# Expert results added in HBM tile by tile, instead of stored and added to the shared sums at the end

## The chip, the cores and the metric

The kernel runs on one core of a Trainium2 chip. A time is the device time of one execution in microseconds. Its engines are TensorE (PE, with its weight loads PEld), VectorE (DVE), ScalarE (ACT), GpSimd (POOL) and SyncE (SP), each with its own queue of instructions, and 16 DMA engines that all queues share. SyncE and GpSimd issue the transfers spoken of here; in this kernel those that scatter by index or add on the way are GpSimd's.

## The reference

One decoder layer over 32 sequences of 128 tokens with 256 channels, in float32: self attention, cross attention and a feed forward block, each with a residual and followed by a layer norm. The block at stake is the last:

```python
h2 = rmsnorm(X, norm2_w).reshape(B * S, d)
probs = softmax(h2 @ router_w)
topw, topi = top_k(probs, 2)            # two of eight experts for a token
combine = one_hot(topi) weighted by softmax(topw)
shared = swiglu(h2, sh_gate, sh_up, sh_down)
eout = silu(h2 @ e_gate[e]) * (h2 @ e_up[e]) @ e_down[e]      # for each expert e
out = layernorm(x + X + shared + sum over e of eout * combine)
```

(`x + X`: the block's own residual and the layer's.)

## The kernel before, in words

`phase_a` does the two attentions and the feed forward block's own attention, pair of sequences by pair (16 pairs of 256 tokens). For each pair it leaves two things in HBM: `h2`, the input of the experts, and the residual sum (`store_sum`, into `scratch["sum"]`, laid out partition by partition).

`phase_b` works in 56 units of up to 256 tokens. Units 0 to 12 are the shared expert on pairs 0 to 12 (`BEFORE` = 13); their results go into `acc`, a [128, 32, 256] tile that stays in SBUF. Meanwhile the routing is computed and GpSimd scatters each token's `h2` row, twice, into slots in HBM that are sorted by expert; two more columns of a slot row hold the row number to which the result goes (`place`) and the weight. Units 13 to 52 are 40 tiles of slots, 31 full ones (256 slots) and 9 halves (128); after four full ones the order is three full and one half by turns. Units 53 to 55 are the shared expert on pairs 13 to 15.

For a tile SyncE loads the slots (`load_slots`, two units ahead; `slot_meta` is a ring of `METAS` buffers for the two columns) and the 1.5 MB of the expert's weights (`load_expert`, one tile ahead, three sets). ScalarE and VectorE split them in a high and a low part. TensorE does gate, up and down. ScalarE multiplies the result by the weight into `y_rows` (`weigh_tile`, three buffers). GpSimd scatters `y_rows` by row number, 128 rows of 1 KB an instruction, two for a full tile and one for a half, 71 in all.

Before the change, each of a token's two results has a row of its own in `scratch["results"]`: the first choice in the first 4096 rows, the second in the next 4096; empty slots go to spare rows behind these. So no two scatters touch the same row, and they wait for nothing but `y_rows`. After every second tile GpSimd adds the residual sums of one pair to `acc` (13 times); the sums of the last three pairs are loaded by SyncE. When all scatters have landed, GpSimd adds first and second results to `acc`, in five groups of pairs (`TOTALS`: pairs 0-1, 13-15, 2-4, 5-8, 9-12), ten accumulating transfers, where the second of a group waits for the first of it.

The end, on each engine: VectorE's `read_down` adds the last three units' products to `acc` when their group is there, the first of them (pair 13) after the last unit's products, then `moments` of each pair in turn (`finish`, pairs 0 and 1 after pair 13). TensorE's last down product waits for the `read_down` of pair 13, whose PSUM buffer it takes. GpSimd does `root` for two pairs at a time, in its queue behind all the adds. ScalarE's `normalize` does the two rows of a pair after that, SyncE stores the pair.

## Time and profile before

| | us |
|---|---|
| three runs | 1161.53, 1163.83, 1164.55 |
| median | 1163.83 |
| profiled execution | 1161.53 |
| its span, first to last instruction | 1159.7 |

| engine | busy us | share of the span |
|---|---|---|
| PE | 1058.7 | 91% |
| PEld | 992.6 | 86% |
| DVE | 802.2 | 69% |
| ACT | 639.8 | 55% |
| POOL | 421.1 | 36% |

| transfers of the change | count | KB each | us from issue to landing |
|---|---|---|---|
| `results_scratch<-kept_late` (scatter) | 71 | 128 | not shown |
| `acc<-sum_scratch`, GpSimd | 13 | 256 | not shown |
| `acc<-sum_scratch`, SyncE | 1 | 768 | not shown |
| `acc<-results_scratch` | 2 | 512 | 6.6 |
| `acc<-results_scratch` | 4 | 768 | 10.4 |
| `acc<-results_scratch` | 4 | 1024 | 13.7 |

The shares are means over stages that differ, so they don't say what a stage waits for; the windows do. In the profile `kept_late` is `y_rows`, `kept_weights` holds the slot rows and SiLU's results, and a transfer's idle time is that of the queue that issues it. "DMA share" is the mean busy share of the 16 DMA engines, and GB/s what they moved.

### The profile page before, as it was taken

How to read it: one execution, taken by the hardware profiler on the slowest of the kernel's cores; microseconds unless marked ns; L12 is line 12 of the kernel's file. 1: busy time of each engine (PE TensorE's matmuls, PEld its weight loads, DVE VectorE, ACT ScalarE, POOL GpSimd, SP SyncE). 2: the span in 40 equal slices, each digit the busy share in tenths (PEclk: the TensorE clock that was granted, in tenths of full speed). 3: DMA queues.
4: the chain of work that ended last, by engine and by line, in shares of the span. 5: the costliest groups of instructions: out<-in, count | busy, mean ns of one | idle time of the engine just before them, and what ended most of it. 6: DMA issues, size and time to landing. Idle time of an engine off the chain costs nothing. (4 is left out here: it accounts for less than half of the span.)

```text
span 1159.7 us, 32282 instructions
## 1 busy us (share of the span) xinstructions
PE 1058.7 (91%) x12782; PEld 992.6 (86%) x12782; DVE 802.2 (69%) x1387; ACT 639.8 (55%) x1337; POOL 421.1 (36%) x484
## 2 busy tenths in 40 slices
PE   3789999999999999999867988999999999999960
PEld 2678898999888999899756978999999999999960
DVE  1668778777778777887547523477788788888534
ACT  1244555556555655566634222367777778778515
POOL 4243333344443334434210576302323323322324
PEclk8999999999999999999986978999999999999985
DMA  7585454544554443440215422337888888776098
GB/s 210 99 194 108 90 110 93 120 113 82 130 111 93 111 104 71 81 75 30 92 38 167 169 92 87 129 113 247 270 270 270 280 285 260 274 268 228 33 196 239
DMA packets 288165, 174.90 MB, mean 151 GB/s; under 512 B 220016, under 2 KB 254448, under 8 KB 286928
## 3 DMA queue, kind: packets, MB, share of 16 engines
q1 hardware_dynamic: 276640, 140.79, 44.3%
q0 software_dynamic: 9792, 29.57, 9.5%
q10 hardware_dynamic: 1584, 2.49, 0.6%
q8 instruction: 102, 1.67, 0.6%
q14 instruction: 47, 0.39, 0.1%
HBM read 129.87 MB, written 52.30 MB: 157 GB/s over the span
## 5 line engine op out<-in xcount | busy, mean ns | idle before, releaser
L1775 POOL DMA_INDIRECT results_scratch<-kept_late,slot_meta x71 | 87.1, 1227 | 258.2 <-ACT kept_late L1385 247.3
L1620 DVE TENSOR_TENSOR prod<-kept_weights,up 128x512 f32<-128x512 f32 (+1 forms) x112 | 71.7, 641 | 78.2 <-PE up L1267 27.0
L684 ACT ACTIVATE p3t<-psum 128x512 f32<-128x512 f32 x128 | 68.8, 595 | 89.3 <-PE psum L533 89.3
L1360 ACT ACTIVATE kept_weights<-gate 128x512 f32<-128x512 f32 (+1 forms) x112 | 62.5, 558 | 56.9 <-PE gate L1267 33.4
L1343 ACT ACTIVATE we_hi<-w_raw 128x1024 fp32r<-128x1024 f32 x81 | 85.7, 1059 | 5.7 <-PE down L1289 5.7
L1367 ACT ACTIVATE act_hi<-prod 128x512 fp32r<-128x512 f32 x94 | 59.3, 631 | 51.0 <-DVE prod L1620 37.5
L855 DVE TENSOR_REDUCE max<-psum 128x16 f32<-128x2048 f32 x32 | 73.3, 2292 | 18.2 <-PE psum L519 18.2
L374 PE MATMUL psum<-kept_room,x_hi 128*128 128x512 f32 (+1 forms) x256 | 62.4, 367 | 18.3 <-POOL x_lo L931 18.3
L1629 DVE TENSOR_TENSOR act_lo<-prod,act_hi 128x512 fp32r<-128x512 f32 x94 | 64.5, 686 | 11.9 <-ACT act_hi L1367 9.1
L935 POOL TENSOR_TENSOR ctx_lo<-ctx_t,ctx_hi 128x512 fp32r<-128x512 f32 x16 | 20.6, 1287 | 137.6 <-ACT ctx_hi L594 137.6
L1351 ACT ACTIVATE tok_hi<-turned,norm 128x256 fp32r<-128x256 f32 (+1 forms) x112 | 45.1, 455 | 40.2 <-PE turned L1244 26.0
L374 PEld LDWEIGHTS psum<-kept_room,x_hi 128*128 128x128 f32 x256 | 42.2, 197 | 25.8 <-issue 21.4
L878 DVE RECIPROCAL rden<-psum 128x256 f32<-128x256 f32 x32 | 56.2, 1757 | 10.1 <-PE psum L546 10.1
L1609 DVE SCALAR_TENSOR_TENSOR tok_lo<-turned,norm,tok_hi 128x256 fp32r<-128x256 f32 (+1 forms) x112 | 46.6, 457 | 20.5 <-ACT tok_hi L1351 12.3
L1757 POOL DMA_INDIRECT slots_scratch<-h_rows,slot_index x56 | 54.6, 976 | 16.7 <-issue 15.0
L1602 DVE TENSOR_TENSOR we_lo_place<-w_raw,we_hi 128x1024 fp32r<-128x1024 f32 x42 | 51.3, 1222 | 12.3 <-ACT we_hi L1343 10.0
L1602 DVE TENSOR_TENSOR we_lo<-w_raw,we_hi 128x1024 fp32r<-128x1024 f32 x39 | 47.6, 1220 | 9.3 <-ACT we_hi L1343 7.4
L1267 PE MATMUL gate<-tok_hi,we_hi 128*128 128x256 f32 x248 | 51.1, 287 | 0.0
L1267 PE MATMUL up<-tok_lo,we_hi 128*128 128x256 f32 x248 | 49.9, 283 | 0.0
L1267 PE MATMUL gate<-tok_lo,we_hi 128*128 128x256 f32 x248 | 49.8, 282 | 0.0
L1267 PE MATMUL up<-tok_hi,we_hi 128*128 128x256 f32 x248 | 49.8, 282 | 0.0
L1385 ACT ACTIVATE kept_late<-down,slot_meta 128x256 f32<-128x256 f32 x71 | 30.2, 471 | 33.8 <-PE down L1289 33.8
(314 smaller groups left out, 3403.9 us busy)
## 6 DMA issues: line engine op xcount, KB each, us to landing
w_raw<-in_w_gate SPq DMA_DIRECT2D x27, 512.0 KB
w_raw<-in_w_up SPq DMA_DIRECT2D x27, 512.0 KB
w_raw<-in_w_down SPq DMA_DIRECT2D x27, 512.0 KB
slots_scratch<-in_empty SPq DMA_DIRECT2D x35, 258.0 KB, 3.8
kept_weights<-slots_scratch SPq DMA_DIRECT2D x31, 258.0 KB
raw_gate<-in_w_gate SPq DMA_DIRECT2D x13, 512.0 KB
h_rows<-in_w_up SPq DMA_DIRECT2D x13, 512.0 KB
h_rows<-in_w_down SPq DMA_DIRECT2D x13, 512.0 KB
```

The lines of the kernel that those rows point to most:

```text
L374: mm = pe.matmul(dst, x(dk), y(dk), start=(n == 1), stop=(n == 3 * DK))
L684: act.activation(p3t[:, a, 4 * j:4 * j + 4, :], bank[f"s3t_{a}"][:, 512 * j:512 * (j + 1)].rearrange("p (h n) -> p h n", h=4), ACT.Exp)\
L855: half_step(dve.tensor_reduce(max3[:, a, :], bank[f"s3_{a}"].rearrange("p (h n) -> p h n", h=H), AX.X, ALU.max, negate=True))
L878: half_step(dve.reciprocal(rden3[:, a, :], bank[f"pv3_{a}"][:, DK * S:2 * DK * S]))
L1267: mm = pe.matmul(bank[:, fi * UT:(fi + 1) * UT], wp[:, kind, dk * DFF + f * P:dk * DFF + (f + 1) * P], hp[:, n % 2, dk, :], start=(m == 0) ...
L1343: act.activation(w_hi[:, kind, :], raw_of(use)[kind], ACT.Copy).then_inc(w_hi_done, 1)
L1360: act.activation(used(silu[:, h, :], n), used(gate[h][:, :], n), ACT.Silu).then_inc(silu_done, 1)
L1367: act.activation(act_hi[:, n % 2, h * FH:(h + 1) * FH, :], prod[:, h, :].rearrange("p (f n) -> p f n", f=FH), ACT.Copy).then_inc(act_hi_do ...
L1602: dve.tensor_tensor(w_lo[:, kind, :], raw_of(use)[kind], w_hi[:, kind, :].bitcast(F32), ALU.subtract).then_inc(w_lo_done, 1)
L1620: dve.tensor_tensor(used(prod[:, h, :], n), used(silu[:, h, :], n), used(up[h][:, :], n), ALU.mult).then_inc(prod_done, 1)
L1629: dve.tensor_tensor(act_lo[:, n % 2, h * FH:(h + 1) * FH, :], prod[:, h, :].rearrange("p (f n) -> p f n", f=FH), act_hi[:, n % 2, h * FH:( ...
L1775: pool.indirect_dma_start(out=scratch["results"], out_offset=bass.IndirectOffsetOnAxis(ap=slot_meta[:, i % METAS, j, 0:1].bitcast(I32), ax ...
```

## The change

The two rows of a token become one. `scratch["total"]` takes the residual sums from `store_sum`, and each tile's scatter adds its rows to it in HBM (`compute_op=ALU.add`). Two tiles can hold the same token, so before it issues a tile's adds GpSimd waits until those of the tile before have landed (`y_added`). At the end the totals are read once: SyncE loads the group of pairs 13 to 15, GpSimd adds the other four groups to `acc`. The adds of residual sums between the tiles are gone, and `slot_meta` is a ring of 6, whose reuse also waits for the adds.

```diff
--- before.py
+++ after.py
@@ -49,7 +49,7 @@
 GB = 4
 GROUPS = B // GB
 ROW = D + 2
-METAS = 9
+METAS = 6
 RAW_FROM = 12
 SECOND_FROM = 2
 KINDS = ("w_gate", "w_up", "w_down")
@@ -336,7 +336,7 @@
                             sp.dma_start(dst[DH * i:DH * (i + 1), :, DH * i:DH * (i + 1)], blocks[i]).then_inc(done[job], 16)
                     elif job == "store_sum":
                         after(sp, "sum", pair)
-                        sp.dma_start(scratch["sum"][:, rows, :], x2_x3[:, :, :]).then_inc(done[job], 16)
+                        sp.dma_start(scratch["total"][0:P * B, :].rearrange("(p b) d -> p b d", p=P)[:, rows, :], x2_x3[:, :, :]).then_inc(done[job], 16)
                     elif job == "store_h2":
                         after(sp, "norm_h2", pair)
                         sp.dma_start(scratch["h2"][:, rows, :], h2_in[:, :, :]).then_inc(done[job], 16)
@@ -1014,14 +1014,14 @@
         act_hi = sb("act_hi", [P, 2, FT, UT], F32R)
         act_lo = sb("act_lo", [P, 2, FT, UT], F32R)
         y_rows = kept["late"][:, :].rearrange("p (i j d) -> p i j d", i=3, j=2)
-        place = sb("place", [P, 2, B], I32)
+        place = sb("place", [P, B], I32)
 
         slot_meta = sb("slot_meta", [P, METAS, 2, ROW - D])
 
         raw_gate = sb("raw_gate", [P, WC])
-        passed = h_rows[:, :, :].rearrange("p b d -> p (b d)")[:, RAW_FROM * ROW:RAW_FROM * ROW + 2 * WC]
+        sent = h_rows[:, :, :].rearrange("p b d -> p (b d)")[:, RAW_FROM * ROW:RAW_FROM * ROW + 2 * WC]
         raws = [[w_raw[:, 1, k, :] for k in range(3)], [w_raw[:, 0, k, :] for k in range(3)],
-                [raw_gate[:, :], passed[:, 0:WC], passed[:, WC:2 * WC]]]
+                [raw_gate[:, :], sent[:, 0:WC], sent[:, WC:2 * WC]]]
 
         ident, norm2, logit = kept["ident"], kept["norm2"], kept["logit"]
         tri = sb("tri", [P, P])
@@ -1071,9 +1071,7 @@
         gate_up_ready, silu_done, prod_done = sem("gate_up_ready"), sem("silu_done"), sem("prod_done")
         act_hi_done, act_lo_done = sem("act_hi_done"), sem("act_lo_done")
         down_ready, down_read = sem("down_ready"), sem("down_read")
-
-        sent = [sem(f"sent{i}") for i in range(3)]
-        sums_added = sem("sums_added")
+        y_added = sem("y_added")
         route, route_max, route_exp, ratio_ready, ratio_exp = (
             sem(n) for n in ("route", "route_max", "route_exp", "ratio_ready", "ratio_exp"))
         chosen_done, ranked, rank_read, index_done, table_done = (
@@ -1124,7 +1122,7 @@
         def up_at(k):
             return 2 * k + 2
 
-        first_results, second_results = (scratch["results"][i * P * B:(i + 1) * P * B, :].rearrange("(p b) d -> p b d", p=P) for i in range(2))
+        totals = scratch["total"][0:P * B, :].rearrange("(p b) d -> p b d", p=P)
 
         def parts_of(n):
 
@@ -1142,9 +1140,9 @@
 
             return sum(is_half(k) for k in range(FIRST_TILE, n + 1))
 
-        def sent_upto(i):
-
-            return 16 * sum(parts_of(FIRST_TILE + k) for k in range(i % 3, i, 3))
+        def added_upto(i):
+
+            return sum(parts_of(FIRST_TILE + k) for k in range(i))
 
         def used(b, n):
 
@@ -1168,7 +1166,7 @@
             def _(sp):
                 sp.dma_start(consts, t["route"]).then_inc(loaded, 16)
                 sp.dma_start(tri[:, :], t["tri"]).then_inc(loaded, 16)
-                sp.dma_start(place[:, :, :].rearrange("p i b -> p (i b)"), t["place"]).then_inc(loaded, 16)
+                sp.dma_start(place[:, :], t["place"]).then_inc(loaded, 16)
 
                 def load_rows(g):
                     b = slice(g * GB, (g + 1) * GB)
@@ -1194,8 +1192,8 @@
                     if i >= 2:
                         sp.wait_ge(turned_done, FIRST_TILE + i - 1)
                     if i >= METAS:
-
-                        sp.wait_ge(down_read, FIRST_TILE + i - METAS + 3 + 1)
+                        sp.wait_ge(down_read, FIRST_TILE + i - METAS + 1)
+                        sp.wait_ge(y_added, 16 * added_upto(i - METAS + 1))
                     parts = parts_of(FIRST_TILE + i)
                     sp.dma_start(slot_rows[:, i % 2, 0:parts, :], tile_rows("slots", i)).then_inc(rows_loaded[i % 2], 16)
                     sp.dma_start(slot_meta[:, i % METAS, 0:parts, :], tile_rows("slots", i)[:, :, D:ROW]).then_inc(rows_loaded[i % 2], 16)
@@ -1212,13 +1210,16 @@
                 load_expert(2)
                 for i in range(2, TILES):
                     load_slots(i)
-                    if i == METAS:
-
-                        sp.dma_start(acc[:, 2 * BEFORE:B, :], scratch["sum"][:, 2 * BEFORE:B, :]).then_inc(loaded, 16)
                     if i + 1 < TILES:
                         sp.wait_ge(w_lo_done, split_count(FIRST_TILE + i - 2, 2))
                         load_expert(i + 1)
 
+
+                sp.wait_ge(y_added, 16 * added_upto(TILES))
+                sp.wait_ge(w_lo_done, split_count(AFTER_TILES - 1, 2))
+
+                b = slice(2 * BEFORE, B)
+                sp.dma_start(acc[:, b, :], totals[:, b, :]).then_inc(total_loaded[total_of[BEFORE]], 16)
                 for pair in range(PAIRS):
                     sp.wait_ge(norm_done, pair + 1)
                     sp.dma_start(out[:, 2 * pair:2 * pair + 2, :], acc[:, 2 * pair:2 * pair + 2, :]).then_inc(out_stored, 16)
@@ -1379,7 +1380,7 @@
                     if i == 0:
                         act.wait_ge(down_read, FIRST_TILE)
                     if i >= 3:
-                        act.wait_ge(sent[i % 3], sent_upto(i))
+                        act.wait_ge(y_added, 16 * added_upto(i - 2))
                     act.wait_ge(rows_loaded[i % 2], 32 * (i // 2 + 1))
                     for j in range(parts_of(n)):
                         ins = act.activation(y_rows[:, i % 3, j, :], down[n % 2][:, j * D:(j + 1) * D], ACT.Copy,
@@ -1637,12 +1638,12 @@
                         dve.tensor_copy(pair, src).then_inc(down_read, 1)
                     else:
                         dve.wait_ge(down_read, n)
-                        dve.wait_ge(total_loaded[total_of[pair_of(n)]], 32)
+                        dve.wait_ge(total_loaded[total_of[pair_of(n)]], 16)
                         dve.tensor_tensor(pair, src, pair, ALU.add).then_inc(down_read, 1)
 
                 def moments(pair):
                     if pair < FIRST_TILE:
-                        dve.wait_ge(total_loaded[total_of[pair]], 32)
+                        dve.wait_ge(total_loaded[total_of[pair]], 16)
                     else:
                         dve.wait_ge(down_read, pair + TILES + 1)
                     for n in range(2 * pair, 2 * pair + 2):
@@ -1738,8 +1739,8 @@
                 pool.memset(ones[:, :], 1.0).then_inc(ones_b_set, 1)
                 pool.memset(half_power[:, :], -0.5).then_inc(pool_set, 1)
                 pool.wait_ge(loaded, 16 * 3)
-                pool.tensor_copy(kept["rows"][:, :, D].bitcast(I32), place[:, 0, 0:GB]).then_inc(pool_set, 1)
-                pool.tensor_copy(h_rows[:, :, D].bitcast(I32), place[:, 0, GB:B]).then_inc(pool_set, 1)
+                pool.tensor_copy(kept["rows"][:, :, D].bitcast(I32), place[:, 0:GB]).then_inc(pool_set, 1)
+                pool.tensor_copy(h_rows[:, :, D].bitcast(I32), place[:, GB:B]).then_inc(pool_set, 1)
                 pool.wait_ge(pool_set, 3)
                 pool.wait_ge(index_done, 1)
 
@@ -1748,9 +1749,8 @@
                     b = slice(g * GB, (g + 1) * GB)
                     if which == 1:
                         pool.wait_ge(scattered[g % 2], 16 * GB * (g // 2 + 1))
-                        pool.tensor_copy(rows_of(b)[:, :, D].bitcast(I32), place[:, 1, b]).then_inc(pool_set, 1)
                     pool.tensor_copy(rows_of(b)[:, :, D + 1], rows[f"w{which + 1}"][:, b]).then_inc(pool_set, 1)
-                    pool.wait_ge(pool_set, 4 + k + sum(w for _, w in SENDS[:k + 1]))
+                    pool.wait_ge(pool_set, 4 + k)
 
                 def scatter(g, which):
                     for b in range(g * GB, (g + 1) * GB):
@@ -1767,39 +1767,26 @@
                     weights_of_choice(g, which, k)
                     scatter(g, which)
 
-                def send_tile(i):
+                def add_tile(i):
 
                     pool.wait_ge(down_read, FIRST_TILE + i + 1)
                     pool.wait_ge(rows_loaded[i % 2], 32 * (i // 2 + 1))
+                    if i > 0:
+                        pool.wait_ge(y_added, 16 * added_upto(i))
                     for j in range(parts_of(FIRST_TILE + i)):
                         pool.indirect_dma_start(
-                            out=scratch["results"], out_offset=bass.IndirectOffsetOnAxis(ap=slot_meta[:, i % METAS, j, 0:1].bitcast(I32), axis=0),
-                            in_=y_rows[:, i % 3, j, :], in_offset=None).then_inc(sent[i % 3], 16)
+                            out=scratch["total"], out_offset=bass.IndirectOffsetOnAxis(ap=slot_meta[:, i % METAS, j, 0:1].bitcast(I32), axis=0),
+                            in_=y_rows[:, i % 3, j, :], in_offset=None, compute_op=ALU.add).then_inc(y_added, 16)
 
                 for i in range(TILES):
-                    send_tile(i)
-
-                    if i % 2 == 1 and i // 2 < BEFORE:
-                        b = slice(i // 2 * 2, i // 2 * 2 + 2)
-                        pool.dma_start(acc[:, b, :], scratch["sum"][:, b, :], accum_op=ALU.add).then_inc(sums_added, 16)
-                for i in range(3):
-                    pool.wait_ge(sent[i], sent_upto(TILES + (i - TILES) % 3))
-                pool.wait_ge(sums_added, 16 * BEFORE)
-                pool.wait_ge(loaded, 16 * 4)
-
-                def add_results(which, g):
-                    b = slice(2 * TOTALS[g][0], 2 * TOTALS[g][-1] + 2)
-                    if which == 1:
-                        pool.wait_ge(total_loaded[g], 16)
-                    pool.dma_start(acc[:, b, :], (first_results, second_results)[which][:, b, :], accum_op=ALU.add).then_inc(total_loaded[g], 16)
-
-
-                add_results(0, 0)
-                add_results(0, 1)
-                for g in range(len(TOTALS)):
-                    add_results(1, g)
-                    if g + 2 < len(TOTALS):
-                        add_results(0, g + 2)
+                    add_tile(i)
+
+                pool.wait_ge(y_added, 16 * added_upto(TILES))
+                for g, pairs in enumerate(TOTALS):
+                    if pairs[0] < FIRST_TILE:
+                        b = slice(2 * pairs[0], 2 * pairs[-1] + 2)
+                        pool.wait_ge(down_read, pairs[-1] + 1)
+                        pool.dma_start(acc[:, b, :], totals[:, b, :], accum_op=ALU.add).then_inc(total_loaded[g], 16)
 
                 def root(pair):
 
@@ -1824,9 +1811,7 @@
         "v1": nc.dram_tensor("v1_scratch", (B * S, D), F32, kind="Internal").ap(),
         "h2": nc.dram_tensor("h2_scratch", (P, B, D), F32, kind="Internal").ap(),
         "slots": nc.dram_tensor("slots_scratch", (ROWS, ROW), F32, kind="Internal").ap(),
-        "sum": nc.dram_tensor("sum_scratch", (P, B, D), F32, kind="Internal").ap(),
-
-        "results": nc.dram_tensor("results_scratch", (2 * B * S + ROWS, D), F32, kind="Internal").ap(),
+        "total": nc.dram_tensor("total_scratch", (B * S + ROWS, D), F32, kind="Internal").ap(),
     }
     with ExitStack() as ctx:
         def sem(name):
@@ -1900,8 +1885,8 @@
         "head_mask": np.stack([p // DH % 2 == 0, p // DH % 2 == 1, (p // DH % 2 == 1) / DH, (p // DH % 2 == 0) / DH], 1).astype(np.float32),
         "tri": (p[:, None] < p).astype(np.float32),
         "route": route_constants(),
-        "empty": (np.eye(1, ROW, D, dtype=np.int32) * (2 * B * S + np.arange(ROWS, dtype=np.int32))[:, None]).view(np.float32),
-        "place": (B * np.arange(P)[:, None] + np.arange(B) + B * S * np.arange(2)[:, None, None]).transpose(1, 0, 2).reshape(P, -1).astype(np.int32),
+        "empty": (np.eye(1, ROW, D, dtype=np.int32) * (B * S + np.arange(ROWS, dtype=np.int32))[:, None]).view(np.float32),
+        "place": (B * np.arange(P)[:, None] + np.arange(B)).astype(np.int32),
         "wqk1": rows(np.concatenate([by_channel(a("L0_attn_Wq")), by_channel(a("L0_attn_Wk"))]).T),
         "wv1": rows(a("L0_attn_Wv").T), "wo1": rows(a("L0_attn_Wo").T),
         "wq3": rows(a("L0_ffn_wq")), "wk3": rows(a("L0_ffn_wk")),
```

## Rows read from the trace of the kernel before

**Rows 1.** Windows of loop, adds, end: length, busy by engine, clock, DMA share, GB/s.
```profile
784.00:1098.00 314.00, 314.00 (x2649) 314.00 (x2649) 247.54 (x336) 238.76 (x406) 99.24 (x84) 1.00 0.75 246
1100.00:1136.00 36.00, 21.74 (x161) 21.27 (x159) 13.43 (x34) 5.79 (x11) 8.03 (x9) 0.80 0.97 190
1136.00:1160.00 24.00, 0.00 (x0) 0.00 (x0) 9.97 (x44) 15.93 (x32) 14.01 (x33) 0.50 0.79 241
```

**Rows 2.** The chain that ended last, from 1090: start us, us, what.
```profile
1095.32 5.06 DMA results_scratch<-kept_late,slot_meta x2
...
1100.67 5.73 DMA acc<-results_scratch
...
1136.51 8.45 DMA acc<-results_scratch
...
1146.11 0.23 POOL neg_mean L1808
...
1148.03 6.00 ACT acc L1393 x12
```

**Rows 3.** Timeline of GpSimd in the expert loop: start us, us, what [idle before].
```profile
785.69 1.50 POOL L1775 DMA_INDIRECT results_scratch<-kept_late,slot_meta  x1 [0.30 <-issue]
...
852.52 1.01 POOL L1775 DMA_INDIRECT results_scratch<-kept_late,slot_meta  x1 [5.15 <-ACT kept_late L1385]
853.83 1.45 POOL L1775 DMA_INDIRECT results_scratch<-kept_late,slot_meta  x1 [0.30 <-issue]
861.34 0.96 POOL L1775 DMA_INDIRECT results_scratch<-kept_late,slot_meta  x1 [6.05 <-ACT kept_late L1385]
...
871.19 1.46 POOL L1775 DMA_INDIRECT results_scratch<-kept_late,slot_meta  x1 [0.30 <-issue]
877.13 1.27 POOL L1775 DMA_INDIRECT results_scratch<-kept_late,slot_meta  x1 [4.49 <-ACT kept_late L1385]
...
884.54 1.01 POOL L1775 DMA_INDIRECT results_scratch<-kept_late,slot_meta  x1 [5.15 <-ACT kept_late L1385]
```

**Rows 4.** Timeline of GpSimd around the last tile and the first adds.
```profile
1095.32 0.96 POOL L1775 DMA_INDIRECT results_scratch<-kept_late,slot_meta  x1 [0.31 <-issue]
1097.75 1.19 POOL L1775 DMA_INDIRECT results_scratch<-kept_late,slot_meta  x1 [1.47 <-DMA results_scratch<-kept_late,slot_meta]
1100.67 1.89 POOL L1794 DMA_DIRECT2D acc<-results_scratch  x2 [1.74 <-DMA results_scratch<-kept_late,slot_meta]
```

**Rows 5.** Windows: weights alone, one plain scatter, the first adds, the last adds.
```profile
859.00:860.00 1.00, 1.00 (x11) 1.00 (x10) 1.00 (x2) 0.00 (x0) 0.00 (x0) 1.00 1.01 373
1099.00:1100.00 1.00, 1.00 (x11) 1.00 (x10) 0.36 (x1) 0.61 (x1) 0.00 (x0) 1.00 0.37 131
1102.00:1106.00 4.00, 4.00 (x36) 4.00 (x35) 0.55 (x2) 2.07 (x4) 0.56 (x1) 1.00 0.98 157
1130.00:1136.00 6.00, 0.00 (x0) 0.00 (x0) 2.77 (x12) 0.00 (x0) 0.00 (x0) 0.67 1.04 216
```

**Rows 6.** Timeline of SyncE's queue: the load of tile 6's slots.
```profile
798.47 0.38 SPq L1200 DMA_DIRECT2D kept_weights<-slots_scratch  x1
```

**Rows 7.** Timeline of VectorE at the end.
```profile
1114.88 0.69 DVE L1629 TENSOR_TENSOR act_lo<-prod,act_hi 128x512 fp32r<-128x512 f32 x1 [0.70 <-ACT act_hi L1367]
1121.70 0.69 DVE L1641 TENSOR_TENSOR acc<-down,acc 128x512 f32<-128x512 f32 x1 [6.12 <-DMA acc<-results_scratch]
...
1146.86 0.72 DVE L1649 BATCH_NORM_STATS2 stats_b<-acc 128x6 f32<-128x256 f32 x2
...
1147.78 0.72 DVE L1649 BATCH_NORM_STATS2 stats_b<-acc 128x6 f32<-128x256 f32 x2
```

**Rows 8.** Timelines of TensorE and ScalarE at the end.
```profile
1122.54 1.19 PE L1289 MATMUL down<-ws_hi,act_hi 128*128 128x256 f32 x4 [6.26 <-DVE acc L1641]
...
1148.03 7.96 ACT L1393 ACTIVATE acc<-acc,shift,rstd_b 128x256 f32<-128x256 f32 x16 [0.67 <-POOL shift L1813]
```

**Rows 9.** The chain that ended last, from 760: one unit's down product.
```profile
765.23 2.87 PE down L1289 x24
```

## The prediction

> **What bounds the kernel now.** I read the stage windows first, then the chain of waits, then GpSimd's queue in the expert loop and at the end, then VectorE and ScalarE at the end. Through the expert loop TensorE is busy in all 314 us at full clock while the DMA engines are at 0.75 [rows 1]: there the time is TensorE's, and nothing on GpSimd can shorten it. From 1100 to 1136 it turns round: the DMA share is 0.97, TensorE is busy for 21.7 of 36 us, and after that not at all [rows 1]. The chain of the end is almost only transfers `acc<-results_scratch`: they start at 1100.67, the last one lands at 1136.51 + 8.45 = 1144.96, and behind it come one pair's moments, a root and ScalarE's normalization [rows 2]. So two things decide: whether the new serial adds stay hidden under the loop, and how early the ends of the adds let VectorE and ScalarE begin.
>
> **The loop: what is added.** 71 plain scatters become 71 scatters that add in HBM, and before tile i's adds GpSimd waits until those of tile i-1 have landed. Queued behind that wait are only GpSimd's later adds. ScalarE would wait for them at `weigh_tile` (three buffers, as now), SyncE at `load_slots` (six `slot_meta` buffers), and behind SyncE's wait stand the weight loads.
> Room for it: four tiles (full, full, full, half) take from 852.52 to 884.54, 32.0 us [rows 3]. In them the issues of a full tile take 2.77 us (852.52 to 853.83 + 1.45), three times, and those of the half tile 1.27: 9.6 us. With 0.23 us to wake each time, 21.5 us remain, **5.4 us a tile** for the landing L, counted from the end of the issue to the semaphore. Single gaps are 6.06 us (855.28 to 861.34) and, the tightest, 4.48 us (872.65 to 877.13) [rows 3].
> What L is, no row shows, so bounds: below, the plain scatter of the last tile, issued until 1098.94, landed at 1095.32 + 5.06 = 1100.38, gives 1.44 us [rows 2, 4]. Above, the first 512 KB accumulating transfer: issued to about 1101.6, landed at 1106.4, 4.8 us [rows 2, 4]. That one moves 512 KB where a full tile adds 256 KB. At the 157 GB/s of that stretch [rows 5] the missing 262 kB are worth 1.7 us, so I take **L = 3.1 us** on idle DMA engines. Where weights flow at the same time the tile gets perhaps half the rate, 256 KB at 157 GB/s once more, 1.7 us: L = 4.8. Both are under 5.4. The tight gap may be missed by 0.3 us, and the next ones give it back. So the chain costs 0 in the loop, hidden under TensorE. Without that cover it would be 40 landings, 40 x 3.1 = 124 us.
> The Trainium skill, DMA: Bandwidth & Descriptors, section Anatomy of one DMA, fits 2.0 us plus the bytes at 436 GB/s to a transfer of GpSimd: 3.2 us for the 512 KB that took 4.8 here, so the row is above it by half; for a full tile's 256 KB it would give 2.6 us, and the sum would be the same.
> The waits behind it: the slots of tile 6 are loaded at 798.47, tile 0's second add has been issued by 787.19 [rows 3, 6]. That leaves 11.3 us for a landing of 3 to 5, so SyncE isn't held: 0. ScalarE's wait is another two tiles further off: 0.
>
> **The loop: DMA time.** Removed: 13 adds of 256 KB into `acc` and one load of 768 KB. 3.4 MB at the 210 GB/s of the accumulating stretch (216 at a share of 1.04) are 16 us of all engines, and the load 2. Added: the scatters move 9.3 MB. Plain, 131 KB cost 0.37 us of all engines, 26 us in all; at 210 GB/s they cost 44, so +18 [rows 5]. The balance is 0. If adding in HBM went at half of that rate, it would be +44 us on 314, a share of 0.89 instead of 0.75: still hidden. The sum store of the first phase only changes its address, `place` gets smaller, and the small `place` copies drop out of GpSimd's first scatters, which are done long before the first tile needs them: 0 each, under TensorE.
>
> **The end: what goes.** Before: 2 x 4.2 MB of results are added to `acc`, ten transfers. After: one read of the sums, 4.2 MB, of which 3.4 MB are adds on GpSimd's queue and 0.8 MB (pairs 13 to 15) a plain load on SyncE's.
> Start. Tile 38's adds are issued by 1096.28 as now, landed at 1099.4 (L = 3.1). Tile 39's single add is issued by 1100.8 and landed at 1103.9. The first add into `acc` starts at 1104.2, **3.5 us later** than the 1100.67 of before [rows 2, 4].
> Transfers. First bytes 1.3 us on, as before; 3.4 MB at 210 GB/s are 16.2 us, 1 more because the first 4 us go at 157, 0.8 MB of plain load at 373 GB/s are 2.1 [rows 5], then 1 for landing: the last group is there at about 1125.8, or 1126.8 when the first output stores cut in, against 1144.96. The plain load shares the engines with the first adds and lands near 1110.
> Who waits now. VectorE ends the last unit's products at 1115.57, where it waited until 1121.70 for the sums of pair 13 [rows 7]. With these there at 1110 it goes on at once. TensorE's last down product, which started at 1122.54 behind that [rows 8], starts at 1116.3 and takes 2.9 us at full clock [rows 9], to 1119.2. VectorE does the moments of pairs 0 and 1 (one pair 0.92 us, 1146.86 to 1147.78 [rows 7]) till 1118.1, adds pairs 14 and 15, and has from 1120.0 on 14 pairs before it: 12.9 us, to 1132.9. It reaches group 4 (pairs 9 to 12) after seven pairs, at 1126.4: just as it lands. A root of two pairs takes 1.9 us (1146.11 to 1148.03 [rows 2]). GpSimd is free for it from 1108, where it sat behind its adds until 1137.
> ScalarE. 16 normalizations of 128x256 take 7.96 us [rows 8], so 32 take 16, which is 2.0 for two pairs against VectorE's 1.84: ScalarE is the slowest of the three and ends last. It begins at 1120.0 with pairs 0 and 1, must wait for 2 and 3 until 1120.0 + 1.84 + 1.9 = 1123.8, and then works 14 pairs through, 14.0 us, to 1137.8. Before, its last group began at 1148.03 and ended at 1156.0; the span ended at 1159.7, 3.7 us on, for the last store. So the span ends at 1141.5.
>
> **The sum.** 1159.7 - 1141.5 = 18.2 us less. The profiled execution took 1161.5 (1.8 outside its span), so 1143.3 by it. The median of the three runs is 2.3 above that execution: **1145.6 us**, 0.984 of before. The bounds of L give little here: with 1.4 at the end the sums start 3.4 us earlier, but ScalarE's order holds the end, and only the 2.0 us it may be starved at 1122 can be had; with 4.8 they start 3.4 later and VectorE waits for group 4 about that long, +3.4. Own range 1143 to 1150.
>
> **Rivals.**
> (a) *The chain of adds becomes the bound.* Place: GpSimd's wait before each tile. Condition: L above 5.4 us in the mean of a tile. Price: 40 x (L - 5.4) less the 6 us that the buffers lend (11.3 - 5.4). At L = 7 that is 58 us, and the time is 1204; it eats the whole gain from L = 6.0. For it speaks that for a part of each tile weights fill the engines at 373 GB/s and a share of 1.01 [rows 5], that 1 KB rows are the smallest pieces the adds have had, and that L is nowhere shown. Against it, that even 512 KB landed in 4.8.
> The Trainium skill, DMA: Bandwidth & Descriptors, section Latency and other measured facts, puts an HBM access at 0.2 us in the mean and 2 us at high load. An estimate by it, with the read of the old row and the write both at 2 us on top of a plain landing, comes to 5.4 us: the edge of this rival, and at the mean figure no cost. No row here shows an add in HBM under load.
> A middle case of it: L of 5.6 to 5.9 costs 2 to 14 us, and leaves 1148 to 1160.
> (b) *The adds start or run late at the end.* If the landing takes 5 us twice, or the outputs (4.2 MB) take the engines from the last group, group 4 arrives at 1131 or later; each us beyond 1126.4 is paid in full. Up to 8 us: 1147 to 1154. For it speaks that the margin is nothing, against it that the group is only a quarter of the sums.
> (c) *The gain is off the path.* If TensorE's three last units set the end, nothing is won: 1164. Against it: TensorE itself waited 6 us for the adds and idles from 1128 on.
> (d) *Weights come late.* If HBM adds took three times the engine time of mine (+88 us), the loop's share would pass 1.0 and TensorE would starve: slower by 10 us or more, 1155 to 1175.
>
> **Chances.** Forecast 0.60; (b) 0.16; (a) 0.17, of it 0.05 the middle case; (c) 0.02; (d) 0.05. A difference under 0.3% (3.5 us) is about what a measurement here can't tell from none. Faster takes the forecast, (b), the middle case and a little of (d): 0.81. Slower takes 0.12 of (a) and 0.03 of (d): 0.15. Same: 0.04. Range: from 1141 (ScalarE never starved, and 2 us of spread) to 1156, which leaves out about 2 in 10, the slow end of (a) and (d).
>
> **What the profile after should show.** No stretch of the loop with TensorE idle, and its length unchanged at about 313 us; GpSimd's waits there ended by ScalarE, not by a transfer (a transfer would mean (a), and SyncE's slot loads would then slip too). The last tile's add about 2 to 3 us later; four accumulating transfers, the last landing near 1126; VectorE's add of pair 13 without a wait; ScalarE busy without gaps from 1124 to 1138 and last on the chain. Wrong would make it: a landing above 5.4 us, or a rate of HBM adds far below 210 GB/s.

## The result, and the profile after

The changed kernel takes **1183.4 us** in the median of four runs (1180.2 to 1185.9), against 1164.0 for the kernel before: the ratio is **1.017**, with a 95% interval of 1.014 to 1.020. It is slower; 1145.6 was forecast, in a range of 1141 to 1156. The profiled execution took 1180.7 us, its span is 1178.9, 19.2 more than the span before.

The first view is the windows (length, busy by engine, granted clock, DMA share, GB/s), which answer to the loop's row of [rows 1].

```profile
784.00:850.00 66.00, 66.00 (x559) 66.00 (x559) 52.22 (x70) 50.18 (x84) 23.62 (x14) 1.00 0.81 235
850.00:950.00 100.00, 94.75 (x791) 93.72 (x790) 74.91 (x102) 71.82 (x123) 31.07 (x18) 1.00 0.76 218
950.00:1050.00 100.00, 87.75 (x707) 85.49 (x706) 69.37 (x94) 65.56 (x111) 32.89 (x19) 0.98 0.76 221
1050.00:1098.00 48.00, 44.64 (x360) 44.02 (x359) 33.24 (x45) 32.62 (x55) 16.06 (x10) 0.96 0.76 221
...
1110.00:1140.00 30.00, 29.83 (x249) 29.42 (x249) 16.06 (x27) 15.26 (x31) 14.17 (x9) 1.00 0.35 41
```

Up to 850 the loop is as before, TensorE without a gap. From 850 on it loses 5, 12 and 3 us in three stretches, and in two of them the mean granted clock is 0.98 and 0.96. From 1110 to 1140 the weights are through (41 GB/s), TensorE does its last units, and beside it the chain of adds still goes on. The costs of the chain are in the group of GpSimd's adds, and in GpSimd's and ScalarE's waits in the loop (us in total, times, longest).

```profile
L1777 POOL DMA_INDIRECT total_scratch<-kept_late,slot_meta x71 | 123.4, 1738 | 278.4 <-DMA total_scratch<-kept_late,slot_meta 133.7 <-ACT kept_late L1386 100.2 <-DMA slot_meta<-slots_scratch 26.1
```

```profile
POOL total_scratch L1777 <- DMA total_scratch<-kept_late,slot_meta: 115.7, 20, 8.6
POOL total_scratch L1777 <- ACT kept_late L1386: 100.2, 9, 46.5
ACT kept_late L1386 <- DMA total_scratch<-kept_late,slot_meta: 32.1, 12, 4.4
POOL total_scratch L1777 <- DMA slot_meta<-slots_scratch: 26.1, 4, 7.3
```

The last column of the group's first part is the price of one issue: **1738 ns**, where the plain scatter had 1227. And up to 1100, 24 of the waits before a tile's adds now end with a transfer, after 5.9 us in the mean (141.8 in 24). (The slots' semaphore is one that GpSimd waits on too, but the value it asks for is reached when the tile's own slots have landed, and TensorE and ScalarE have waited for that before GpSimd's turn comes; so I read the row that names `slot_meta` as the wait for adds as well.) Before, 39 ended with ScalarE and none with a transfer in that stretch but the last. ScalarE itself waited 32 us for its result buffers. SyncE's waits:

```profile
SPq L1196 <- DMA total_scratch<-kept_late,slot_meta: 170.1, 28, 9.1
SPq L1185 <- DVE we_lo L1603: 18.2, 4, 5.0
```

L1196 is the new wait for landed adds ahead of `load_slots`. It was hit 28 times, and it was forecast at 0. What follows from it shows where three views are laid side by side: GpSimd's timeline, SyncE's, and the windows of one us.

```profile
796.95 1.56 POOL L1777 DMA_INDIRECT total_scratch<-kept_late,slot_meta  x1 [0.30 <-issue]
805.57 1.67 POOL L1777 DMA_INDIRECT total_scratch<-kept_late,slot_meta  x1 [7.05 <-DMA slot_meta<-slots_scratch]
...
867.89 1.94 POOL L1777 DMA_INDIRECT total_scratch<-kept_late,slot_meta  x1 [0.30 <-issue]
876.07 2.00 POOL L1777 DMA_INDIRECT total_scratch<-kept_late,slot_meta  x1 [6.25 <-DMA total_scratch<-kept_late,slot_meta]
878.38 2.03 POOL L1777 DMA_INDIRECT total_scratch<-kept_late,slot_meta  x1 [0.30 <-issue]
886.26 1.56 POOL L1777 DMA_INDIRECT total_scratch<-kept_late,slot_meta  x1 [5.86 <-DMA total_scratch<-kept_late,slot_meta]
```

```profile
875.39 0.38 SPq L1198 DMA_DIRECT2D kept_weights<-slots_scratch  x1
...
877.05 0.36 SPq L1187 DMA_DIRECT2D w_raw<-in_w_gate  x1
...
877.97 0.38 SPq L1187 DMA_DIRECT2D w_raw<-in_w_down  x1
```

```profile
880.00:881.00 1.00, 1.00 (x11) 1.00 (x10) 1.00 (x2) 1.00 (x2) 0.40 (x1) 1.00 1.06 422
...
882.00:883.00 1.00, 1.00 (x11) 1.00 (x10) 0.55 (x2) 1.00 (x3) 0.00 (x0) 1.00 1.10 349
883.00:884.00 1.00, 1.00 (x11) 1.00 (x10) 1.00 (x3) 0.34 (x1) 0.00 (x0) 1.00 1.10 293
884.00:885.00 1.00, 1.00 (x10) 1.00 (x9) 1.00 (x2) 0.00 (x0) 0.00 (x0) 1.00 0.29 40
885.00:886.00 1.00, 1.00 (x11) 1.00 (x10) 0.46 (x1) 0.42 (x2) 0.00 (x0) 1.00 0.00 0
```

An add has landed at 875.38. In the same moment SyncE is let go, loads slots (875.39), and from 877.05 the 1.5 MB of the next weights; GpSimd issues the next adds at 876.07 and 878.38. So they share the engines with the whole burst. The share is over 1.0 until 884 and 0.29 after it; the adds land at about 885.57 (the next issue starts at 886.26, 0.69 after). That is **5.2 us** from the end of the issue at 880.41, and the round begins again. The first landing with weights about, long before SyncE was held, was no shorter: issued until 798.51, landed at 804.88, 6.4 us.

The end, in the chain that ended last (it answers to [rows 2]):

```profile
1139.44 3.89 DMA total_scratch<-kept_late,slot_meta
...
1145.34 20.07 DMA acc<-total_scratch
...
1168.47 6.00 ACT acc L1394 x12
```

The last add lands at 1139.44 + 3.89 = 1143.33, **43.0 us** later than the last scatter before (1100.38, [rows 2]). From there the span needs 35.6 us; before, it needed 59.3. So 43.0 were lost and 23.7 won: 19.3, the whole difference between the spans (19.2).

### The profile page after: what moved, and what is told of

It reads as the page before. It is cut to its first block and busy times, and to the rows that moved or that the text cites. A ratio compares the mean times of both kernels' runs of the same rounds, so it can differ in the third digit from the quotient of the medians.

```text
span 1178.9 us, 32258 instructions
## 1 busy us (share of the span) xinstructions
PE 1065.1 (90%) x12782; PEld 995.9 (84%) x12782; DVE 802.4 (68%) x1387; ACT 640.3 (54%) x1337; POOL 437.2 (37%) x457
## 5 line engine op out<-in xcount | busy, mean ns | idle before, releaser
L1777 POOL DMA_INDIRECT total_scratch<-kept_late,slot_meta x71 | 123.4, 1738 | 278.4 <-DMA total_scratch<-kept_late,slot_meta 133.7
L1368 ACT ACTIVATE act_hi<-prod 128x512 fp32r<-128x512 f32 x94 | 59.3, 631 | 54.4 <-DVE prod L1621 48.1
```

Of the source, the lines that this page charges most:

```text
L1368: act.activation(act_hi[:, n % 2, h * FH:(h + 1) * FH, :], prod[:, h, :].rearrange("p (f n) -> p f n", f=FH), ACT.Copy).then_inc(act_hi_do ...
L1777: pool.indirect_dma_start(out=scratch["total"], out_offset=bass.IndirectOffsetOnAxis(ap=slot_meta[:, i % METAS, j, 0:1].bitcast(I32), axis=0),
```

## The experiments

Three theories were tried. W: the weights that flow at the same time make a landing long. A: the addition itself is what is slow. R: the small `slot_meta` ring ties SyncE to the adds. Ratios are to the kernel before, on the same chip.

**The wait alone, on plain scatters** (kernel before):

```diff
+                    if i > 0:
+                        pool.wait_ge(sent[(i - 1) % 3], sent_upto(i - 1) + 16 * parts_of(FIRST_TILE + i - 1))
```

> The kernel before, with one wait more: GpSimd issues a tile's plain scatters only when those of the tile before have landed. Theory W (the weights that flow at the same time make a landing long, whatever is landed): landings of 5 us and more as in the changed kernel, the chain of 40 is full or nearly so, GpSimd's waits in the loop end with a transfer, 1168 to 1195 us. Theory A (it is the addition in HBM that is slow to land): plain rows land in some 2 to 3 us, the wait is hidden, 1164 us, within 3.

Measured: 1166.3 us, ratio 1.002 (1.0005 to 1.004). GpSimd's waits in the loop:

```profile
POOL results_scratch L1777 <- DMA slot_meta<-slots_scratch: 121.2, 22, 7.1
POOL results_scratch L1777 <- ACT kept_late L1385: 92.9, 9, 49.4
POOL results_scratch L1777 <- DMA results_scratch<-kept_late,slot_meta: 37.7, 8, 5.6
```

```profile
869.56 1.15 POOL L1777 DMA_INDIRECT results_scratch<-kept_late,slot_meta  x1 [0.30 <-issue]
870.71 1.01 POOL L1786 DMA_DIRECT2D acc<-sum_scratch  x1
877.72 1.00 POOL L1777 DMA_INDIRECT results_scratch<-kept_late,slot_meta  x1 [6.01 <-DMA slot_meta<-slots_scratch]
```

The time is that of theory A, the trace that of W: 30 waits end with a transfer, and a plain scatter issued until 870.71 has landed by about 877, 6 us later. The time for W missed because plain scatters are issued 0.5 us faster each than adding ones, which leaves room for just such a landing; the run with plain scatters below bears that out. So landings are long without any addition, but that alone costs next to nothing.

**The adds and the short end without the order** (kernel before; a token's second result keeps its own row and isn't read at the end):

```diff
-            in_=y_rows[:, i % 3, j, :], in_offset=None).then_inc(sent[i % 3], 16)
+            in_=y_rows[:, i % 3, j, :], in_offset=None, compute_op=ALU.add).then_inc(sent[i % 3], 16)
...
-                add_results(0, 0)
-                add_results(0, 1)
-                for g in range(len(TOTALS)):
-                    add_results(1, g)
...
+                for g, pairs in enumerate(TOTALS):
+                    if pairs[0] < FIRST_TILE:
+                        pool.dma_start(acc[:, b, :], first_results[:, b, :], accum_op=ALU.add)...
```

> The changed kernel's adds and its short end without the order between tiles: a token's two results go to rows of their own again, so no add waits for another, and the end reads the first rows only. Left out: the second choice's result of each token. Theory W and my forecast of the end: with the chain gone nothing else costs, 1145 us, within 4, TensorE busy throughout the loop. Theory A: the adds load the DMA engines or GpSimd enough to hold the loop, 1155 us or more.

Measured: 1143.7 us, ratio 0.984 (0.981 to 0.986), span 1141.5. The group of adds in GpSimd, and ScalarE at the end:

```profile
L1777 POOL DMA_INDIRECT results_scratch<-kept_late,slot_meta x71 | 113.2, 1594 | 247.9 <-ACT kept_late L1387 238.4 <-issue 9.5
```

```profile
1121.30 2.07 ACT L1395 ACTIVATE acc<-acc,shift,rstd_b 128x256 f32<-128x256 f32 x4 [5.24 <-POOL shift L1800]
1125.24 13.86 ACT L1395 ACTIVATE acc<-acc,shift,rstd_b 128x256 f32<-128x256 f32 x28 [1.87 <-POOL shift L1800]
```

TensorE is busy in all 314 us of the loop, at a DMA share of 0.82 (0.75 before). An adding scatter costs GpSimd 1594 ns even where it waits for nothing. ScalarE does two pairs at 1121.3, waits, and works the other 14 through from 1125.2 to 1139.1, as forecast with 1120.0, 1123.8 and 1137.8. Its last result is 1.3 us later than forecast (1139.1), and the last store needs 2.4 us behind it instead of 3.7 (span 1141.5), so the exact hit of the span owes 1.3 us to luck. The end was right in its steps; without the order it would have been the whole story.

**Little weight traffic** (changed kernel; from the fourth expert tile on, only the first eighth of each weight buffer is loaded, the rest keeps old weights):

```diff
+                        part = slice(0, WC if i < 3 else WC // 8)
-                        sp.dma_start(raws[i % 3][k], t[n][bass.ds(e, 1), :, :]...
+                        sp.dma_start(raws[i % 3][k][:, part], t[n][bass.ds(e, 1), :, part]...
```

> The changed kernel, with each load of an expert's weights from the fourth on cut to its first eighth (the rest of the buffer keeps old weights, so the result is another one). Theory W: the adds land in 2.2 to 3 us as they do at the end of the changed kernel, the chain is hidden, 1140 to 1148 us. Theory A: landings stay at 5 us and more, 1175 us or more.

Measured: 1144.6 us, ratio 0.984 (0.982 to 0.987). Every wait, the ring of six and the additions are still there. GpSimd's waits:

```profile
POOL total_scratch L1778 <- ACT kept_late L1387: 219.7, 35, 48.3
```

35 of 40 end with ScalarE again, and SyncE waited for adds once, 0.4 us. That is theory W: without the traffic beside it the chain doesn't overflow.

**A ring of nine** (changed kernel):

```diff
-METAS = 6
+METAS = 9
```

> The changed kernel with nine slot_meta buffers instead of six, so SyncE's slot and weight loads are held by landed adds three tiles later. Theory R (the small ring couples SyncE to the adds and so sends every burst of weights together with the next adds): most of TensorE's stalls go and landings get shorter, 1150 to 1165 us. Theory W alone: the chain of landings is the bound and only its buffers grow, ScalarE's three result buffers hold next, 1175 to 1184 us.

Measured: 1159.5 us, ratio 0.996 (0.994 to 0.998), so 2% under the changed kernel. SyncE's waits and the last of the chain:

```profile
SPq L1185 <- DVE we_lo_place L1603: 81.2, 18, 5.7
SPq L1185 <- DVE we_lo L1603: 78.8, 18, 8.1
...
SPq L1198 <- PE turned L1245: 18.6, 18, 1.5
```

```profile
1118.48 3.67 DMA total_scratch<-kept_late,slot_meta
...
1124.15 20.09 DMA acc<-total_scratch
```

SyncE no longer waits for adds at all, TensorE loses 2 us of the loop instead of 21. The last add still lands at 1122.15, 21.8 us behind the plain scatters of before, and 35.6 us later the span ends, as in the changed kernel. So R is real: it makes 24 of the 40 us by which the changed kernel is slower than the run without the order. The other 16 are still there with nine buffers. (By the profiles the ring takes 27.2 us off the chain, but in this run the chain starts 6.1 us later than in the changed kernel, at 791.90 instead of 785.84.)

**The chain with plain scatters** (changed kernel; the additions are left out, a row keeps the last result written):

```diff
-  in_offset=None, compute_op=ALU.add).then_inc(y_added, 16)
+  in_offset=None).then_inc(y_added, 16)
```

> The changed kernel with its scatters plain instead of adding; the waits between tiles, the ring of six and the short end stay. Left out: the additions, so a row keeps the last result written to it. By what the first four runs showed (plain scatters under the weights landed as late as adding ones, but are issued in 1.2 us instead of 1.6 and wake sooner): the chain shortens by some 0.4 to 0.5 us an issue, 71 of them, 30 us, which is more than the ring's coupling costs, and the time is 1145 to 1160 us. If the coupling by the ring alone makes the stalls, it stays above 1175.

Measured: 1147.6 us, ratio 0.985 (0.982 to 0.987). The group of scatters in GpSimd:

```profile
L1777 POOL DMA_INDIRECT total_scratch<-kept_late,slot_meta x71 | 85.0, 1197 | 274.3 <-DMA slot_meta<-slots_scratch 119.9 <-ACT kept_late L1386 83.6 <-DMA total_scratch<-kept_late,slot_meta 53.9
```

The order, the ring of six and all weights are there, and the chain fits: 1197 ns an issue instead of 1738. Over 71 that is 38 us less, and the last landing came 42 us sooner. The landings stayed long: up to 1100, 31 waits end with a transfer, after 5.6 us in the mean (173.8 in 31), against 5.9 in the changed kernel. I had expected GpSimd to wake sooner, and it doesn't: in the run with the wait alone a plain scatter is issued at 1104.14, 0.70 us after the landing at 1103.44. SyncE waited for landed scatters for 4 us in all. So the ring does no harm as long as the chain keeps up.

**Weights in three bursts**, with the ring of nine and with the ring of six (changed kernel):

```diff
                     for k, n in enumerate(KINDS):
+                        if last is not None:
+                            sp.wait_ge(w_lo_done, split_count(last, k))
                         sp.dma_start(raws[i % 3][k], ...
...
-                        sp.wait_ge(w_lo_done, split_count(FIRST_TILE + i - 2, 2))
-                        load_expert(i + 1)
+                        load_expert(i + 1, FIRST_TILE + i - 2)
```

> The changed kernel with nine slot_meta buffers, and each of an expert's three weight loads issued as soon as its own buffer is free, instead of all three after the last one is. Theory W (an add lands only when the burst of weights issued about with it is through): three bursts of 512 KB in place of one of 1.5 MB, landings of 3 to 4.5 us instead of 5 to 6, the chain ends up to 18 us sooner, 1142 to 1152 us. Against it: the DMA share in the loop is 0.81 anyway, so an add may meet some burst wherever it is issued, 1155 to 1162 us as with nine buffers alone.

Measured: 1152.3 us, ratio 0.988 (0.986 to 0.991). SyncE's loads of one expert, and the end of the chain:

```profile
883.66 0.36 SPq L1189 DMA_DIRECT2D raw_gate<-in_w_gate  x1
884.92 0.36 SPq L1189 DMA_DIRECT2D h_rows<-in_w_up  x1
887.95 0.33 SPq L1189 DMA_DIRECT2D h_rows<-in_w_down  x1
```

```profile
1110.89 3.81 DMA total_scratch<-kept_late,slot_meta
...
1116.71 20.21 DMA acc<-total_scratch
```

The loads are 1.3 and 3.0 us apart instead of 0.5. The mean gap that a transfer ends fell from 5.15 us (159.5 us in 31, ring of nine alone) to 4.81 (129.9 in 27). The last add lands at 1114.70, 7.4 us sooner, and the time is 7.2 us less. But most of this isn't the bursts' doing: the chain got only 1.5 us shorter (330.3 to 328.8 us), and it starts 6.0 us sooner. SyncE's load of the third tile's slots and GpSimd's first add, with the ring of nine alone and then with three bursts:

```profile
772.74 0.38 SPq L1198 DMA_DIRECT2D kept_weights<-slots_scratch  x1
791.90 1.61 POOL L1777 DMA_INDIRECT total_scratch<-kept_late,slot_meta  x1 [48.90 <-ACT kept_late L1386]
```

```profile
766.71 0.38 SPq L1200 DMA_DIRECT2D kept_weights<-slots_scratch  x1
785.88 1.61 POOL L1778 DMA_INDIRECT total_scratch<-kept_late,slot_meta  x1 [43.77 <-ACT kept_late L1387]
```

The slot load comes before the first spread load of weights and is already 6.0 us sooner. From 640 to 745 TensorE was busy for 89.0 us with the ring of nine alone, and for 92.2 with three bursts, though the two kernels do the same there; why they differ is open. So the time came out at the upper edge of what W expected largely by luck. What the loop shows for three bursts is landings 0.3 us shorter in the mean, and 1.5 us of the chain.

> The same spread of the weight loads with the ring of six of the changed kernel. If spreading makes the chain fit the tile, SyncE is hardly held and the ring's size doesn't matter: within 3 us of the run with nine. If the chain still lags, the ring holds SyncE, and a held SyncE issues all three loads at once again: 1170 us or more.

Measured: 1171.8 us, ratio 1.006 (1.001 to 1.010).

```profile
SPq L1198 <- DMA total_scratch<-kept_late,slot_meta: 133.6, 26, 7.6
```

As the second case had it: the chain still lags, so the ring still holds SyncE, and it was 19.5 us dearer than the ring of nine. The chain is 14.9 us longer than there, and starts 4.0 us later.

**One more shared unit behind the tiles** (ring of nine and spread loads; VectorE copies the last pairs' products and GpSimd adds the totals to all pairs):

```diff
-BEFORE = 13
+BEFORE = 12
...
-                dve.tensor_tensor(pair, src, pair, ALU.add).then_inc(down_read, 1)
+                dve.tensor_copy(pair, src).then_inc(down_read, 1)
```

> Nine slot_meta buffers and spread weight loads as in the run before, and one more unit of the shared expert behind the tiles: BEFORE is 12, four shared units (36 us of TensorE) cover the end of the chain. VectorE copies the last pairs' products to acc as it does the others', and GpSimd adds the totals to all of them, the last group after the last unit. With nine buffers and spread loads the last add landed 20 us behind the last tile's down product and each us of it was paid; the chain now ends 9 us earlier against the shared units: 1142 to 1147 us. If instead the DMA engines or VectorE bound the end, as with the last group added late, 1148 to 1153.

Measured: 1149.5 us, ratio 0.987 (0.984 to 0.989). GpSimd's adds and ScalarE's normalizations at the end:

```profile
1106.58 1.66 POOL L1767 DMA_INDIRECT total_scratch<-kept_late,slot_meta  x1 [2.98 <-DMA total_scratch<-kept_late,slot_meta]
1110.81 3.67 POOL L1778 DMA_DIRECT2D acc<-total_scratch  x4 [2.57 <-DMA total_scratch<-kept_late,slot_meta]
1127.19 0.88 POOL L1778 DMA_DIRECT2D acc<-total_scratch  x1 [12.71 <-DVE acc L1635]
```

```profile
1130.08 15.86 ACT L1390 ACTIVATE acc<-acc,shift,rstd_b 128x256 f32<-128x256 f32 x32 [8.49 <-POOL shift L1789]
```

The chain's end is covered now: TensorE runs without a gap from 1089 to 1120. The last of the tiles' adds lands at 1110.5, though, 4.2 us sooner than with three bursts alone and not 9, as the chain starts at 780.37, only 5.5 us sooner. And the last group's add waits in GpSimd's queue until 1127.2 for the last unit, and all the roots stand behind it, so ScalarE starts at 1130.1, where the run without the order had it at 1121.3. TensorE's last product also ended at 1126.2, 5.5 us later than in that run. Some 3.7 us of this were lost ahead of the loop, where a unit of 9 us was taken out and the first add came only 5.3 us sooner than in that run; what cost it there is open. The forecast of 1142 to 1147 failed on these, and the time is in the range of the second case, 1148 to 1153. Both this kernel and the one with three bursts are faster than the kernel before; between the two the intervals overlap.

## Why the prediction was wrong

The chain of adds, from its first issue to its last landing, splits in all kernels into the issues (71 times the mean) and a rest for each of the 40 tiles (landing, wake, the pause between two issues):

| kernel | first issue | chain us | issues us | rest for a tile us | last landing |
|---|---|---|---|---|---|
| before (TensorE sets the pace) | 784.4 | 316.0 | 87.1 | 5.7 | 1100.4 |
| changed | 785.8 | 357.5 | 123.4 | 5.9 | 1143.3 |
| ring of nine | 791.9 | 330.3 | 122.3 | 5.2 | 1122.2 |
| ring of nine, three bursts | 785.9 | 328.8 | 123.9 | 5.1 | 1114.7 |
| ring of six, three bursts | 789.9 | 343.7 | 119.6 | 5.6 | 1133.6 |
| plain scatters in the changed kernel | 784.7 | 316.9 | 85.0 | 5.8 | 1101.6 |

To keep TensorE's pace of 316 us with adding issues, the rest may be (316 - 123.4) / 40 = **4.8 us**. It was 5.9, which over 40 tiles makes the chain 41.5 us longer; with a start 1.4 us later that is the loss of 43.

- **The issue of an adding scatter: the step that failed, and with it the cost of 0 for the chain in the loop.** The room was worked out with the plain scatter's 2.77 us for a full tile [rows 3]. No row showed an adding scatter's issue, and I bounded only its landing, not its issue. It measured 1.59 us unordered and 1.74 in the chain against 1.23, 36 us over 71. The run with plain scatters shows its weight: with the addition gone, the same waits and the same ring cost nothing, while the landings were nearly as long (4.9 us in the mean, 0.3 less, some 12 us over 40 tiles). It is not a cause by itself, as cutting the weights' traffic cured the kernel too: the chain overflows only where the dear issue and the long landing come together.
- **The wake.** Taken as 0.23 us, from waits that ScalarE ends. After a transfer has landed it is 0.69, for plain scatters too: 18 us over 40 tiles. With this and an issue of 1.74 us in the prediction's own four tiles, the room for a landing is 4.0 us and not 5.4.
- **The landing.** Taken as 3.1 on idle engines, 4.8 under weights. Idle it is 2.2 us (3.89 - 1.68, the last add); the 4.8 us from which the 3.1 was worked out were those of a transfer with a second one issued right behind it [rows 4]. Under weights it is 5.2 in the changed kernel (the mean gap of 5.9 less 0.69 of wake), 4.5 with the ring of nine and 4.1 with three bursts; single ones took 6.4. So 4.8 was about right, but it left only 0.6 under a room of 5.4 that was itself too wide, and I counted that as cover enough. The Trainium skill (DMA: Bandwidth & Descriptors, Latency and other measured facts) puts an HBM access under high load at 2 us, from which the prediction had estimated 5.4; the mean here is 5.2, near to it in number. Its ground isn't borne out: it put the excess on the read of the old row and the write, and plain scatters, which read no old row, took 4.9.
- **SyncE isn't held: 0.** Wrong, as it leaned on the chain keeping up. The 11.3 us were a margin for one landing, not for a lag that grows with each tile. The ring of nine against that of six shows it: 24 us.
- **DMA time balances to 0.** Wrong in size, without effect. One adding scatter on idle engines kept all engines busy for 0.31 x 3.89 = 1.2 us, where the plain one took 0.37 and I had 0.62. In the loop the share rose from 0.75 to 0.82 unordered, 22 us of 314, and TensorE lost nothing.
- **The end.** Right but for steps of 1.3 us that cancelled. The last of the adds into `acc` landed 21.8 us after the first was issued (21.6 forecast), and the run without the order ended at the forecast 1141.5.
- **The rival.** (a) came in, in its place and with its signs: waits that end with a transfer, slot loads that slip, slower. It had a chance of 0.12 on the slow side. Its turning point was placed at a landing of 6.0 us; the dearer issue (36 us over 40 tiles) takes 0.9 off that, and the wake of 0.69 instead of 0.23 another 0.5, which is 4.6. The landings of the changed kernel, 5.2, are above it, and those of the ring of nine, 4.5, just below: that kernel is 0.4% faster than the one before. In terms of the chain's end it is plain now: the span ends 35.6 us after the last landing, so the change wins if that comes before 1124.

## What to carry to other kernels

A wait for the transfer before, put ahead of every transfer, makes a chain whose step is issue, landing and wake; set it against the bound engine's step with the issue price of the new operation, not of the one it replaces. Give the landing as it is beside the kernel's own traffic. And a ring that is released by such a chain must be long enough for the chain's lag, or it hands the lag to the queue that feeds the bound engine. Moving work behind the chain covered its end here, but no gain from that was shown (1149.5 against 1152.3 us, with overlapping intervals).

## What the runs showed of the hardware

- An indirect scatter of 128 rows of 1 KB that adds in HBM is issued in 1.56 us on GpSimd, and took 1.9 to 2.6 in places beside weights; the plain one takes 0.96 to 1.5 [rows 3, 4].
- It keeps all 16 DMA engines busy for about 1.2 us, three times the plain one's 0.37 [rows 5], by the window of the last one (share 0.31):

```profile
1139.44:1143.33 3.89, 3.89 (x35) 3.89 (x34) 1.64 (x3) 1.83 (x3) 1.68 (x1) 1.00 0.31 34
```

- A scatter of 128 KB landed as late as a burst of 1.5 MB from another queue that was issued beside it: at 885.57, when the engines had gone quiet at 884.3. A plain one took as long in the run with the wait alone: issued until 870.71, just behind three weight loads (869.30 to 870.50), it had landed by 877.0. The Trainium skill (DMA: Bandwidth & Descriptors, Queues, rings and completion order) says that a semaphore's increment lands only after every earlier write of its DMA engine, across its queues. The landing right behind the burst agrees with that, but plain sharing of the engines would look the same, and no run here tells the two apart.
